# Joined stages of a graph network in shorter spans: weights extended beside the segments, the last bias added in the attention pass, empty places spread over table rows

## Chip, cores and metric

The kernel runs on one core of a Trainium2 chip. The metric is the device time of one execution in microseconds; the median of several executions counts.

## What is computed

Two layers with residual sums around them. Layer 0 is a typed graph convolution (group norm, SiLU, per-type mean over the edges, a product with a weight per type), twice. Layer 1 is graph attention, twice: first with 8 heads of 32 columns, then with one head of 256.

```python
# x: 3125 nodes x 256; 50000 edges (src, dst, type), plus one loop per node in layer 1
h = x @ W; s, d = (h * a_src).sum, (h * a_dst).sum      # per head
e = leaky_relu(s[src] + d[dst], 0.2)
alpha = softmax of e over the edges of one dst
out = segment_sum(h[src] * alpha, dst) + b
x = layernorm(x + layer0(x)); x = layernorm(x + layer1(x))
```

## The kernel before

Nodes lie in 25 blocks of 128. The edges are sorted by node into 416 chunks of 128 places (one per partition); a chunk never holds edges of two blocks, so the last chunk of a block has places without an edge, and the chunks behind the last edge have only such empty places. Each chunk's rows are fetched from a table in HBM by one indirect DMA of GpSimd, with a row number per partition (`take`). `conv_decode` and `attention_decode` write `take`; an empty place gets row 0 there.

The stages follow each other with a barrier between them, so each stage starts when the one before has ended on all engines:

- `prepare` and `typed_features` sort the edges and make the feature table of the convolution. `gather_and_add` then fetches 416 chunks (`a_rows`, L867), adds them up by a one-hot matmul (L923) and adds the result to `acc` (L641). Both are done twice (with `group_norm` between).
- `Segments.prepare` (names `seg_`) finds where nodes begin and end in the sorted list, for the maximum per node.
- `norm_and_features` (names `g_`, first use) makes the layer norm and the product with `W1`. VectorE takes spans of five blocks: `add`, `stats_of`, `normalise`. ScalarE takes the root of a span's variance and copies TensorE's transposes (`g_xt`) and products (`h`).
- `attention_pass` (names `p_`), twice. Work goes in 26 groups of 16 chunks. In turn i VectorE makes the chain of the maximum for group i (logits, four scans, two lowered scores), and between its links the 16 additions to `acc` of group i-1 (`add`, L1688) and the weighting of rows (`mix`, L1697). The order of all of it is written out by hand, on VectorE and, in `sum_rows`, on TensorE. GpSimd fetches rows three groups deep and waits only for the matmuls that free a slot.
- `finish_and_features` (names `g_`, second use) finishes layer 1's first half and makes the product with `W2`. GpSimd multiplies `h` (L1319), VectorE adds and scales in spans of five blocks (L1332, L1338) and takes two products of five out of PSUM (L1327).
- `finish_and_norm` (names `m_`) adds the last bias to x on GpSimd (L1412), finishes the second half, makes the last layer norm and stores. VectorE has L1421 (add the node's own share), L1425 (scale and add x), then the statistics.

`Projection` holds the weights of both `features` stages. Its `extend` (L1144 to L1149) makes 16 more columns of the weights from the attention vectors, so that one product gives `h` and its scores. It is called inside both stages.

## Time and profile before

| | us |
|---|---|
| median of 3 runs (2924.88 to 2926.61) | 2926.12 |
| the profiled execution | 2921.94 |
| span in its trace | 2920.1 |
| busy: TensorE, VectorE, GpSimd, ScalarE | 2265, 2174, 1812, 1351 |

The first instruction of VectorE in each stage, in us from the start of the span, shows how long each stage takes:

| stage | starts at |
|---|---|
| first `gather_and_add` | 345.8 |
| `Segments.prepare` | 1606.3 |
| `norm_and_features` | 1630.7 |
| first `attention_pass` | 1677.8 |
| `finish_and_features` | 2238.1 |
| second `attention_pass` | 2295.1 |
| `finish_and_norm` | 2858.3 |
| end of the span | 2920.1 |

Busy shares are means over stages with different limits, so the argument goes stage by stage.

### The profile page before, as it was taken

The page shows a single profiled execution, that of the slowest core. Times are in us where ns is not written, and L with a number is a line of the kernel's source. Part 1 is how long each engine was busy: PE and PEld are TensorE (multiplying, and loading weights), DVE is VectorE, ACT ScalarE, POOL GpSimd, SP SyncE. Part 2 cuts the span into 40 slices and gives each one's busy share as a digit, 9 for nine tenths or more (in the row PEclk, how much of TensorE's full clock was granted, in tenths as well). Part 3 has the DMA queues.
Part 4 walks back from the last instruction along what each step waited for, and adds up shares of the span by engine and source line. Part 5 has one row for each costly group of instructions (what it writes and reads, how often), then busy time and mean ns, then how long its engine had stood idle before and what let it go on. Part 6 is the DMA issues. An engine that isn't in the chain of part 4 may idle for free. (4 is left out here: it accounts for less than half of the span.)

```text
span 2920.1 us, 44245 instructions
## 1 busy us (share of the span) xinstructions
PE 2265.1 (78%) x9603; PEld 1429.1 (49%) x9603; DVE 2173.9 (74%) x7044; ACT 1350.7 (46%) x3213; POOL 1811.6 (62%) x1841
## 2 busy tenths in 40 slices
PE   7999666777678978777786568888885688888870
PEld 3555344444344543333333456666663566666650
DVE  8999688777766938888887656777776377777767
ACT  2777620000004345555554365666660666666533
POOL 1777377777770037777776077777772477777742
PEclk6999877777878999999999767877877777887875
DMA  2333233333343443333334154444442444444441
GB/s 81 90 90 83 87 95 105 104 104 105 105 100 106 151 132 103 104 103 104 102 104 85 57 150 130 138 138 137 131 122 25 136 135 137 131 137 139 131 66 46
DMA packets 157307, 315.87 MB, mean 108 GB/s; under 512 B 34427, under 2 KB 97254, under 8 KB 157158
## 3 DMA queue, kind: packets, MB, share of 16 engines
q0 software_dynamic: 84992, 221.88, 29.5%
q1 hardware_dynamic: 70398, 90.47, 9.0%
q10 hardware_dynamic: 1768, 1.83, 0.2%
q8 instruction: 58, 0.95, 0.1%
q14 instruction: 91, 0.75, 0.1%
HBM read 257.64 MB, written 56.23 MB: 107 GB/s over the span
## 5 line engine op out<-in xcount | busy, mean ns | idle before, releaser
L867 POOL DMA_INDIRECT a_rows<-feature_table,by_src_take x832 | 801.8, 964 | 477.3 <-issue 234.8
L1659 POOL DMA_INDIRECT p_rows<-node_table,by_dst_take x832 | 788.5, 948 | 383.7 <-issue 244.9
L923 PE MATMUL a_bank<-a_rows,a_hots 128*128 128x256 f32 x1664 | 596.0, 462 | 189.9 <-DMA a_rows<-feature_table,by_src_take 104.2
L1865 PE MATMUL p_bank<-p_rows,p_hots 128*128 128x272 f32 x1664 | 630.2, 524 | 52.9 <-DVE p_rows L1697 35.3
L923 PEld LDWEIGHTS a_bank<-a_rows,a_hots 128*128 128x128 f32 x1664 | 301.9, 216 | 442.4 <-issue 215.0
L1688 DVE TENSOR_TENSOR acc<-acc,p_bank 128x272 f32 x832 | 358.4, 431 | 205.9 <-PE p_bank L1865 136.9
L1865 PEld LDWEIGHTS p_bank<-p_rows,p_hots 128*128 128x128 f32 x1664 | 379.9, 248 | 197.5 <-DVE acc L1688 81.9
L641 DVE TENSOR_TENSOR acc<-acc,a_bank 128x256 f32 x832 | 348.2, 418 | 100.3 <-PE a_bank L923 76.8
L618 DVE TENSOR_SCALAR a_hots<-col,by_src_local,weight 128x128 f32<-128x128 f32 x848 | 300.1, 356 | 95.9 <-issue 52.1
L1066 PE MATMUL f_py<-w_sb,f_ht 128*128 128x512 f32 (+1 forms) x800 | 323.0, 546 | 6.8 <-ACT f_ht L1034 6.8
L1697 DVE TENSOR_TENSOR p_rows<-p_rows,p_p_weights 128x512 f32<-128x512 f32 x416 | 281.4, 677 | 0.1
L310 ACT ACTIVATE a_highs<-a_lanes,d_hi 128x128 f16<-128x128 f16 x416 | 166.9, 401 | 236.6 <-DVE a_chunks L304 236.3
L1027 POOL DMA_INDIRECT sorted_codes<-code_i,dest x160 | 192.4, 1203 | 118.2 <-issue 118.2
L1808 ACT ACTIVATE p_hots<-col,by_dst_local 128x128 f32<-128x128 f32 x832 | 252.8, 386 | 0.0
L1875 PEld LDWEIGHTS p_p_scores<-h,p_columns 128*128 128x128 f32 x1664 | 226.9, 212 | 33.4 <-issue 23.5
L1875 PE MATMUL p_p_scores<-h,p_columns 128*128 x1664 | 216.9, 273 | 22.6 <-ACT p_columns L1823 22.6
L745 ACT COPY a_t_each<-a_t_out 128x224 f32 (+1 forms) x28 | 9.7, 345 | 481.1 <-PE a_t_out L739 481.1
L1066 PEld LDWEIGHTS f_py<-w_sb,f_ht 128*128 128x128 f32 x800 | 149.3, 192 | 128.6 <-issue 114.4
L1833 ACT ACTIVATE p_old<-p_old,seg_goes_on 1x8 f32<-1x8 f32 x52 | 15.6, 300 | 370.9 <-DVE p_old L1776 370.9
L1050 ACT COPY f_y<-f_py 128x512 f32<-128x512 f32 x200 | 106.1, 530 | 164.7 <-PE f_py L1066 164.1
L303 DVE TENSOR_SCALAR a_lanes<-col_h,d_lane 128x128 f16<-128x128 f16 x420 | 126.4, 301 | 49.7 <-ACT acc L843 49.7
L311 ACT ACTIVATE a_lows<-a_lanes,d_lo 128x128 f16<-128x128 f16 x416 | 160.4, 386 | 0.0
(400 smaller groups left out, 3374.2 us busy)
## 6 DMA issues: line engine op xcount, KB each, us to landing
feature_table<-f_y SPq DMA_DIRECT2D x50, 896.0 KB, 4.3
p_lists<-local_rows SPq DMA_DIRECT2D x52, 512.0 KB, 4.0
a_rows<-feature_table,by_src_take POOLq DMA_INDIRECT x832, 2.7
p_rows<-node_table,by_dst_take POOLq DMA_INDIRECT x832, 2.8
node_table<-h SPq DMA_DIRECT2D x10, 660.0 KB, 3.4
w_sb<-in_L_gnn_conv_w SPq DMA_DIRECT2D x4, 896.0 KB, 8.6
sorted_codes<-code_i,dest POOLq DMA_INDIRECT x160
out<-x_sb SPq DMA_DIRECT2D x4, 640.0 KB
```

Source lines behind the costliest of these rows:

```text
L618: v.tensor_scalar(hot[:, slot, :], S.col[:, 0:P], E.local[:, bass.ds(c, 1)], weight[:, bass.ds(c, 1)], ALU.is_equal, ALU.mult).then_inc(ho ...
L641: v.tensor_tensor(part, part, banks[u % len(banks)][:, 0:width], ALU.add).then_inc(added, 1)
L867: pool.indirect_dma_start(rows[:, c % RING, :], None, table, bass.IndirectOffsetOnAxis(ap=E.take[:, c:c + 1], axis=0)).then_inc(arrived[c ...
L923: pe.matmul(banks[u % len(banks)][:, 0:CH], hot[:, u % PAIR, :], rows[:, u, :], start=True, stop=True).then_inc(done, 1)
L1027: pool.indirect_dma_start(sorted_codes, bass.IndirectOffsetOnAxis(ap=S.dest[0:ROWS, c:c + 1], axis=0), S.code_i[0:ROWS, c:c + 1], None).th ...
L1066: ins = pe.matmul(p_y[q][:, 0:n], ht[b // U % 2][:, k, b % U * P:(b % U + 1) * P], w_sb[:, k, :, :].rearrange("p t n -> p (t n)")[:, a:a + ...
L1659: pool.indirect_dma_start(rows[:, c % SLOTS, 0:HROW], None, node_table, bass.IndirectOffsetOnAxis(ap=E.take[:, c:c + 1], axis=0)).then_inc ...
L1688: v.tensor_tensor(part, part, banks[c % BANKS][:, 0:ACCW], ALU.add).then_inc(added, 1)
L1697: v.tensor_tensor(part, part, weight, ALU.mult).then_inc(mixed, 1)
L1808: ins = act.activation(part[:, k, :], S.col[:, 0:P], ACT.Abs, scale=-1.0, bias=E.local[:, c + k:c + k + 1])
L1865: pe.matmul(banks[c % BANKS][:, 0:ACCW], hot[:, c % SLOTS, :], rows[:, c % SLOTS, :], start=True, stop=True).then_inc(summed, 1)
L1875: ins = pe.matmul(p_scores[:, c * 2 * HEADS:(c + 1) * 2 * HEADS], columns[:, c, :], own_flat[:, bass.ds(at[c], 2 * HEADS)], start=True, st ...
```

## The change

- **Empty places**: `fill_up` gives an empty place the number of its own partition as row, and not row 0. It replaces the last instruction of both decodes by two.
- **Weights**: the extension of both weight matrices moves to `Segments.prepare`, where its DMAs are SP's first ones; `Projection` no longer loads or extends.
- **Spans**: `norm_and_features` takes spans of 2, 3, 5, 5, 5, 5 blocks, and puts `normalise` of a span ahead of `stats_of` of the next. `finish_and_features` adds and scales block by block, and GpSimd multiplies in the same spans. `finish_and_norm` has spans of 5, 5, 5, 5, 3, 2, and VectorE itself normalises the last two blocks.
- **Last bias**: it is added to x at the start of the second attention pass, by five instructions of VectorE from a row that TensorE spreads into PSUM; GpSimd's additions in `finish_and_norm` are gone.
- **Attention pass**: four additions and two `mix` of the last group stand ahead of the wait for the rows of this one, and TensorE's `sum_rows` are shifted to match.

```diff
+def fill_up(v, S, step, E, taken):
+    nobody = E.hi[:, 0:CHUNKS]
+    step(v.tensor_scalar(nobody, taken, 0.0, S.row[:, 0:1], ALU.is_equal, ALU.mult))
+    v.scalar_tensor_tensor(E.take[:, :], taken, -1.0, nobody, ALU.add, ALU.max)
...
-        v.tensor_scalar(E.take[:, :], tf, -1.0, 0.0, ALU.add, ALU.max)
+        fill_up(v, S, step, E, tf)
...
+SPANS = [(0, 2), (2, 5), (5, 10), (10, 15), (15, 20), (20, BLOCKS)]
...
-                F.extend(v, step)
-                for s in range(0, BLOCKS, U):
-                    if s + U < BLOCKS:
-                        add(s + U)
-                        stats_of(s + U)
-                    normalise(s)
+                for n in range(len(SPANS)):
+                    if n + 1 < len(SPANS):
+                        add(n + 1)
+                    normalise(n)
+                    if n + 1 < len(SPANS):
+                        stats_of(n + 1)
...
+                take_root(0)
+                for n, (a, z) in enumerate(SPANS):
+                    if n + 1 < len(SPANS):
+                        take_root(n + 1)
+                    for b in range(a, z):
                         act.wait_ge(F.turned, b + 1)
...
-                for s in range(0, BLOCKS, U):
-                    part = per_head(h[:, s:s + U, 0:CH])
-                    pool.tensor_tensor(part, part, wide(myself[:, s:s + U, :]), ALU.mult).then_inc(scaled, 1)
+                for a, z in SPANS:
+                    part = per_head(h[:, a:z, 0:CH])
+                    pool.tensor_tensor(part, part, wide(myself[:, a:z, :]), ALU.mult).then_inc(scaled, 1)
...
+                def finish(b):
+                    for n, (a, z) in enumerate(SPANS):
+                        if b == a:
+                            v.wait_ge(scaled, n + 1)
+                    step(v.tensor_tensor(result[:, b, :], result[:, b, :], h[:, b, 0:CH], ALU.add))
+                    part = per_head(result[:, b:b + 1, :])
+                    v.tensor_tensor(part, part, wide(total[:, b:b + 1, :]), ALU.mult).then_inc(ready, 1)
...
+                for b in range(BLOCKS + AHEAD):
+                    if b < BLOCKS:
+                        finish(b)
+                    if b >= AHEAD and on_vector(b - AHEAD):
+                        take(b - AHEAD)
...
-            @block.gpsimd
-            def _(pool):
-                pool.wait_ge(loaded, 16)
-                for s in range(0, BLOCKS, U):
-                    pool.tensor_tensor(x[:, s:s + U, :], x[:, s:s + U, :], bias_sb[:, :].unsqueeze(1).to_broadcast([P, U, CH]), ALU.add).then_inc(based, 1)
...
+LAST_SPANS = [(0, 5), (5, 10), (10, 15), (15, 20), (20, 23), (23, BLOCKS)]
...
+                a, z = LAST_SPANS[FINAL]
+                v.wait_ge(rooted, FINAL + 1)
+                step(v.reciprocal(root[:, a:z], root[:, a:z]))
+                v.wait_ge(noted, 2 * FINAL + 1)
+                for b in range(a, z):
+                    v.tensor_scalar(x[:, b, :], x[:, b, :], down[:, b:b + 1], root[:, b:b + 1], ALU.add, ALU.mult).then_inc(normed_v, 1)
...
+                if plus:
+                    v.wait_ge(bias_spread, 1)
+                    for s in range(0, BLOCKS, 5):
+                        v.tensor_tensor(x_sb[:, s:s + 5, :], x_sb[:, s:s + 5, :], p_bias.unsqueeze(1).to_broadcast([P, 5, CH]), ALU.add)
...
+                    if i >= 2:
+                        v.wait_ge(rescaled, 2 * (i - 1))
+                    add(i, 0)
+                    add(i, 1)
+                    mix(i - 1, 2)
+                    add(i, 2)
+                    mix(i - 1, 3)
+                    add(i, 3)
                     v.wait_ge(landed[i % PARTS], before[i % PARTS] + G16 * 16 * (i // PARTS + 1))
...
-                    sum_rows(i, 0, 4)
+                    sum_rows(i, 0, 7)
                     if here:
                         pe.wait_ge(logits, i + 1)
```

The turn of one group on VectorE. Before, from the turn's last `mix` (L1697) over the rescaling (L1706, L1707) into the next group's logits (L1718, L1723):

```order
L1697 TENSOR_TENSOR p_rows<-p_rows,p_p_weights 128x2x256
L1706 ISA
L1706 SCALAR_TENSOR_TENSOR acc<-p_p_chain,acc 128x256
L1707 ISA
L1707 SCALAR_TENSOR_TENSOR acc<-p_p_chain,acc 128x16
L1718 TENSOR_TENSOR p_logit<-p_rows,p_scores 128x128
L1688 TENSOR_TENSOR acc<-acc,p_bank 128x272
L1723 SCALAR_TENSOR_TENSOR p_logit<-p_logit 128x128
```

The same place of the changed kernel (L1729 is `add`, L1738 `mix`, L1771 and L1774 the logits; ISA rows set an address):

```order
L1748 SCALAR_TENSOR_TENSOR acc<-p_p_chain,acc 128x16
L1729 TENSOR_TENSOR acc<-acc,p_bank 128x272
L1729 ISA
L1729 TENSOR_TENSOR acc<-acc,p_bank 128x272
L1738 TENSOR_TENSOR p_rows<-p_rows,p_p_weights 128x2x256
L1729 ISA
L1729 TENSOR_TENSOR acc<-acc,p_bank 128x272
L1738 TENSOR_TENSOR p_rows<-p_rows,p_p_weights 128x2x256
L1729 ISA
L1729 TENSOR_TENSOR acc<-acc,p_bank 128x272
L1771 TENSOR_TENSOR p_logit<-p_rows,p_scores 128x128
```

Four additions and two `mix` that stood behind the first logit instruction, which waits for the rows, now stand ahead of it.

The start of `finish_and_features` on VectorE, before (L1144 to L1149 is `extend`, L1332 and L1338 add and scale a span):

```order
L1275 RECIPROCAL g_total<-g_total 128x200
L1144 TENSOR_TENSOR g_prod<-g_w,g_a 128x512 x2
L1146 TENSOR_REDUCE g_score<-g_prod 128x4
L1149 COPY g_w<-g_score 128x2x8 x2
L1332 TENSOR_TENSOR acc<-acc,h 128x5x256
L1338 TENSOR_TENSOR acc<-acc,g_total 128x5x256
L1332 TENSOR_TENSOR acc<-acc,h 128x5x256
L1327 COPY h<-g_h 128x272 x2
```

And in the changed kernel (L1359 adds, L1361 scales, L1354 takes a product out of PSUM):

```order
L1303 RECIPROCAL g_total<-g_total 128x200
L1359 TENSOR_TENSOR acc<-acc,h 128x256
L1361 TENSOR_TENSOR acc<-acc,g_total 128x256
L1359 TENSOR_TENSOR acc<-acc,h 128x256
L1361 TENSOR_TENSOR acc<-acc,g_total 128x256
L1359 TENSOR_TENSOR acc<-acc,h 128x256
L1361 TENSOR_TENSOR acc<-acc,g_total 128x256
L1359 TENSOR_TENSOR acc<-acc,h 128x256
L1361 TENSOR_TENSOR acc<-acc,g_total 128x256
L1354 COPY h<-g_h 128x272
```

`extend` is gone from here, and one instruction over five blocks has become five over one block each, with a product taken out of PSUM between them.

The end of `finish_and_norm` on VectorE in the changed kernel; before, the five blocks 20 to 24 were one span, and ScalarE did what L1465 does:

```order
L1455 TENSOR_SCALAR m_down<-m_stats 128x2
L1459 RECIPROCAL m_root<-m_root 128x3
L1462 RECIPROCAL m_root<-m_root 128x2
L1465 TENSOR_SCALAR x_sb<-x_sb,m_down,m_root 128x256 x2
```

## Rows read from the trace of the kernel before

**Rows 1.** The page's costliest groups: line, tiles, count, busy us, mean ns

```profile
L1688 DVE TENSOR_TENSOR acc<-acc,p_bank 128x272 f32 x832 | 358.4, 431 | 205.9 <-PE p_bank L1865 136.9
L1697 DVE TENSOR_TENSOR p_rows<-p_rows,p_p_weights 128x512 f32<-128x512 f32 x416 | 281.4, 677 | 0.1
```

**Rows 2.** Last gathers on GpSimd's timeline: start, us, operation, idle before

```profile
873.24 0.94 POOL L867 DMA_INDIRECT a_rows<-feature_table,by_src_take  x1 [0.30 <-issue]
...
1590.61 0.95 POOL L867 DMA_INDIRECT a_rows<-feature_table,by_src_take  x1 [0.30 <-issue]
...
2198.11 0.94 POOL L1659 DMA_INDIRECT p_rows<-node_table,by_dst_take  x1 [0.30 <-issue]
```

**Rows 3.** Line L1659 in the second attention pass: first and last start, landing

```profile
L1659 POOL DMA_INDIRECT p_rows<-node_table,by_dst_take x416: 942/946/1144, 2295.7 to 2815.5; - x139
...
DMA to landing us min/median/max: 2.7/2.8/4.8
```

**Rows 4.** Stretches: busy us per engine, clock, DMA share, GB/s at the end

```profile
2170.00:2180.00 10.00, 8.60 (x39) 6.42 (x39) 6.13 (x20) 3.93 (x7) 7.57 (x9) 0.73 0.43 107
...
2190.00:2195.00 5.00, 4.72 (x20) 3.64 (x19) 3.25 (x12) 0.71 (x3) 3.78 (x5) 0.67 0.92 83
```

**Rows 5.** TensorE's last gather matmuls in the two convolution passes

```profile
881.28 1.19 PE L923 MATMUL a_bank<-a_rows,a_hots 128*128 128x256 f32 x2 [0.21 <-DMA a_rows<-feature_table,by_src_take]
...
1598.42 0.67 PE L923 MATMUL a_bank<-a_rows,a_hots 128*128 128x256 f32 x2 [0.48 <-DVE a_hots L618]
```

**Rows 6.** VectorE in the first attention pass: logits of a middle and the last group

```profile
2141.54 0.29 DVE L1718 TENSOR_TENSOR p_logit<-p_rows,p_scores 128x128 f32<-128x128 f32 x1 [2.97 <-DMA p_rows<-node_table,by_dst_take]
...
2206.29 0.29 DVE L1718 TENSOR_TENSOR p_logit<-p_rows,p_scores 128x128 f32<-128x128 f32 x1 [7.08 <-DMA p_rows<-node_table,by_dst_take]
```

**Rows 7.** VectorE in the second attention pass: the last group's logits

```profile
2824.81 0.29 DVE L1718 TENSOR_TENSOR p_logit<-p_rows,p_scores 128x128 f32<-128x128 f32 x1 [8.02 <-DMA p_rows<-node_table,by_dst_take]
```

**Rows 8.** VectorE's two long waits in the segments stage

```profile
1613.75 0.59 DVE L1534 TENSOR_TENSOR seg_final<-seg_p_next,seg_code 128x416 f32<-128x416 f32 x1 [3.23 <-PE seg_p_next L1574]
...
1618.99 0.19 DVE L1539 COPY seg_first<-seg_node 128x26 f32<-128x26 f32 x1 [4.47 <-ACT seg_node L1602]
```

**Rows 9.** Norm and features, VectorE: `extend`'s products, two adds a span apart

```profile
1635.59 1.29 DVE L1144 TENSOR_TENSOR g_prod<-g_w,g_a 128x512 f32<-128x512 f32 x2 [1.11 <-DMA g_a<-in_L_gnn_att_dst]
...
1649.40 1.49 DVE L1213 SCALAR_TENSOR_TENSOR x_sb<-x_sb,acc 128x1280 f32<-128x1280 f32 x1
...
1654.94 1.48 DVE L1213 SCALAR_TENSOR_TENSOR x_sb<-x_sb,acc 128x1280 f32<-128x1280 f32 x1
```

**Rows 10.** Norm and features, ScalarE: the copy of block 5

```profile
1648.72 0.37 ACT L1258 COPY g_xt<-g_t 128x256 f32<-128x256 f32 x1
```

**Rows 11.** Finish and features, GpSimd

```profile
2239.20 12.50 POOL L1319 TENSOR_TENSOR h<-h,acc 128x1280 f32<-128x1280 f32 x5 [40.15 <-DVE acc L1273]
```

**Rows 12.** Finish and features, VectorE: `extend`'s two products

```profile
2242.75 4.44 DVE L1144 TENSOR_TENSOR g_prod<-g_w,g_a 128x512 f32<-128x512 f32 x2 [1.92 <-DMA g_a<-in_L_gnn_att_dst]
```

**Rows 13.** Finish and features, TensorE: the products of blocks 0, 3 and 8

```profile
2256.18 2.15 PE L1175 MATMUL g_h<-g_w,g_xt 128*128 128x272 f32 x4
...
2262.56 1.08 PE L1175 MATMUL g_h<-g_w,g_xt 128*128 128x272 f32 x4
...
2269.26 1.08 PE L1175 MATMUL g_h<-g_w,g_xt 128*128 128x272 f32 x4
```

**Rows 14.** The last stage, GpSimd

```profile
2861.17 15.20 POOL L1412 TENSOR_TENSOR x_sb<-x_sb,m_bias 128x1280 f32<-128x1280 f32 x5 [44.76 <-DMA m_bias<-in_L_gnn_b]
```

**Rows 15.** The last stage, VectorE: first, second and end of last span

```profile
2861.08 12.56 DVE L1421 SCALAR_TENSOR_TENSOR acc<-h,acc 128x256 f32<-128x256 f32 x5
...
2880.60 2.06 DVE L1421 SCALAR_TENSOR_TENSOR acc<-h,acc 128x256 f32<-128x256 f32 x5
...
2906.81 0.17 DVE L1433 TENSOR_SCALAR m_down<-m_stats 128x5 f32<-128x5 f32 x1
```

**Rows 16.** The last stage, ScalarE: the last normalising

```profile
2909.21 4.08 ACT L1452 ACTIVATE x_sb<-x_sb,m_root 128x256 f32<-128x256 f32 x10
```

More of the change, by code:

```diff
@@ L377, in rest @@
         step(v.tensor_copy(tf, ti))
-        v.tensor_scalar(E.take[:, :], tf, -1.0, 0.0, ALU.add, ALU.max)
+        fill_up(v, S, step, E, tf)
     return rest
@@ L1251, in _, with take_root @@
             def _(act):
[L1252 to L1256 removed]
+                def take_root(n):
+                    a, z = SPANS[n]
+                    act.wait_ge(noted, n + 1)
+                    act.activation(root[:, a:z], stats[:, a:z, 1], ACT.Sqrt, bias=S.eps[:, 0:1]).then_inc(rooted, 1)
+                take_root(0)
[3 more added lines that the diff above has]
+                    for b in range(a, z):
                         act.wait_ge(F.turned, b + 1)
@@ L1275, in weigh_self, with finish_and_features @@
     step(v.reciprocal(total[:, :, :], total[:, :, :]))
-def finish_and_features(nc, S, sem, name, acc, h, bias, w, a_src, a_dst, heads, table):
-    U = Projection.U
+def finish_and_features(nc, S, sem, name, acc, h, bias, weights, table):
+    AHEAD = 3
     own, weighed, scaled, ready, bias_loaded, bias_turned, bias_kept = (
@@ L1375, in _, with finish_and_norm @@
                         take(b)
-def finish_and_norm(nc, S, sem, name, x, acc, h, bias, out):
-    U = Projection.U
-    own, weighed, loaded, based, noted, rooted, lowered, normed, stored = (
-        sem(name + n) for n in ("own", "weighed", "loaded", "based", "noted", "rooted", "lowered", "normed", "stored"))
+LAST_SPANS = [(0, 5), (5, 10), (10, 15), (15, 20), (20, 23), (23, BLOCKS)]
+def finish_and_norm(nc, S, sem, name, x, acc, h, out):
+    own, weighed, noted, rooted, lowered, normed, normed_v, stored = (
+        sem(name + n) for n in ("own", "weighed", "noted", "rooted", "lowered", "normed", "normed_v", "stored"))
+    FINAL = len(LAST_SPANS) - 1
     with ExitStack() as ctx:
@@ L1649, in attention_pass @@
         own_flat = h[:, :, :].rearrange("p b w -> p (b w)")
+        if plus:
+            x_sb, bias = plus
+            bias_row = low[0:1, :, :].rearrange("p c h -> p (c h)")
+            bias_in, bias_spread = sem(name + "bias_in"), sem(name + "bias_spread")
+            p_bias = p_weights[:, P:P + CH]
         def slots(i):
@@ L1663, in _ @@
             def _(sp):
+                if plus:
+                    sp.dma_start(bias_row, bias.unsqueeze(0)).then_inc(bias_in, 16)
                 for g in range(NG):
@@ L1851, in _ @@
                 regs = [pe.alloc_register(f"{name}own_at{u}") for u in range(G16)]
+                if plus:
+                    pe.wait_ge(bias_in, 16)
+                    pe.matmul(p_bias, S.ones[0:1, :], bias_row, start=True, stop=True).then_inc(bias_spread, 1)
                 def sum_rows(i, a, b):
@@ L1934, in gnn @@
         S.ident_b = keep(ctx, "ident_b", [P, P], BF16)
-        S.above = keep(ctx, "above", [P, P])
         S.down = keep(ctx, "down", [P, P])
@@ L1950, in gnn @@
             by_src = Placement(nc, conv, lasting, "by_src_", 15, True)
+            S.above = keep(conv, "above", [P, P])
+            S.zeros = keep(conv, "zeros", [P, CHUNKS], FP16)
+            S.group = keep(conv, "group", [P, P])
             S.col_i = keep(conv, "col_i", [P, WIDE], INT32)
```

261 lines of the change are left out of this document (124 added, 137 removed).

## Prediction

> **What bounds the kernel now.** I read the stage table first, then GpSimd's timeline in the four gather stages, the stretches at their ends, then the chain of waits and VectorE's timeline in the short stages between. In the gather stages GpSimd sets the pace: one gather takes 0.95 us and the next starts 0.30 behind it, so 416 of them take (2815.5 - 2295.7) / 415 = 1.25 us each, 20.0 us for a group of 16 [rows 2, 3]. The change does not touch that pace, about 520 us four times, 71% of the span. What can move is the rest: what follows the last gather of a stage, and the stages without gathers.
>
> What follows the last gather is odd in the trace. A gather lands 2.8 us after its start (median) [rows 3], but the last group of the first attention pass, whose last gather starts at 2198.11 [rows 2], is taken up at 2206.29, after a wait of 7.08 us on the DMA [rows 6]. In the same stretch the DMA engines are 92% busy for 83 GB/s, where 10 us earlier they were 43% busy for 107 [rows 4]. The transfers have the same size, so a byte costs (0.92/83) / (0.43/107) = 2.8 times as much. This is where chunks come that have no edge at all, and all 128 of their places read row 0 of the table. So the reader is to see here a queue that builds up because one row is read again and again.
>
> In the stages without gathers VectorE or TensorE is the bound, and two of them show VectorE held up by GpSimd: in the last stage five instructions of VectorE take 12.56 us while GpSimd adds the bias for 15.20 us, and 2.06 us once GpSimd is done [rows 14, 15]. GpSimd's part is five instructions of 3.0 us, VectorE's first five each wait for about one of them.
>
> **Empty places.** With 128 different rows I take the landing at the usual 2.8 us.
> - First attention pass: the last group is ready at 2198.11 + 2.8 = 2200.9, against 2206.29: 5.4 us earlier [rows 2, 6].
> - Second: 2815.5 + 2.8 = 2818.3, against 2824.81: 6.5 us [rows 3, 7].
> - First convolution pass: the last matmul starts at 881.28, and could at 873.24 + 2.8 = 876.0: 5.2. At the slower clock one chunk keeps TensorE about 1.19 us of 1.25 [rows 5], so I take 4.9.
> - Second convolution pass: 1598.42 against 1590.61 + 2.8 = 1593.4; VectorE has a little more per chunk there, so I take 4.3 of the 5.0 [rows 2, 5].
> - Cost: a second instruction in each decode, on the path to the next stage. A two-input instruction of this width takes 0.59 us [rows 8], so 0.6 us each, 1.2 in all.
> Both ends: if the landing doesn't change, 0 in place of 21.1; if it does in full, 5.4 + 6.5 + 5.2 + 5.0 = 22.1. I take 21.1 - 1.2 = 19.9, since nothing but the address tells these transfers from the earlier ones.
>
> The Trainium skill speaks against this: DMA: Bandwidth & Descriptors, How a descriptor splits into AXI transactions, counts the cost of a descriptor by its size and by whether it starts on a 256 B boundary. Row 0 starts on one, and most of rows 1 to 127 of the attention's 1056 B rows do not; by that rule the spread reads would cost no less, and the sum would lack the 21.1 us. The trace's 2.8 times dearer byte at equal size is not of that rule's making, so I follow the trace and keep the rule as a rival.
>
> **Attention pass, order.** Behind the landing of the last group nothing of GpSimd is left, so VectorE's own list counts. Now it is 2238.1 - 0.9 (barrier) - 2206.3 = 30.9 us, and in the second pass 2858.3 - 0.9 - 2824.8 = 32.6 [rows 6, 7]; the two stage starts are in the stage table. Four additions and two `mix` leave it: 4 x 0.43 + 2 x 0.68 = 3.1 us by their durations [rows 1], some 2.6 where they overlap. TensorE is also ahead by as much (its sums 0 to 6 are done before the logits), which takes waits of VectorE on it out of the last turn; I allow 1.8 us for the first pass, and 3.4 for the second, which lost that much more at the slower clock. So 4.4 and 6.0 us. Bounds: 0 (the moved work is not finished before the rows land) and 8 each.
> In the middle of the pass the moved work lies in the wait for rows: the turn at 2141.54 had idled 2.97 us in it [rows 6]. Behind the waiting logits instruction VectorE has the whole turn queued; ahead of it now stand 4 x 0.35 + 2 x 0.60 = 2.6 us that wait for TensorE's sums, about 3.7 us with its pace. By adding up the turn this leaves 18.7 us of the 20.0 that GpSimd takes. It costs nothing as long as it stays under 20.0.
>
> **Segments stage.** Each `extend` is two products of 1.29 us together, a reduction and two copies, about 2.8 us [rows 9]. They lie in VectorE's waits of 3.23 and 4.47 us [rows 8]. The first may be late by its DMAs: I take 0.2 us, with bounds 0 and 2.8 (no cover). SP has six loads ahead of the lists, some 5 us later, with 17 us left to the end of the stage.
>
> **Norm and features.** `extend` and its wait leave the path (3.9 us), and the first normalised block comes about 8 us earlier. But this is not the gain. ScalarE takes the root of span n+1 ahead of the copies of span n, and that root now needs `stats_of(n+1)`, which stands behind `normalise(n)`. So the copy of block 5 waits for the statistics of blocks 10 to 14. VectorE does a span of five in 1654.94 - 1649.40 = 5.5 us [rows 9], so 15 blocks of statistics and 10 of normalising come to about 15.9 us from 1630.7: block 5 is copied at 1646.6, against 1648.72 [rows 10]. From there on TensorE needs 1.14 us a block, 5.7 a span, as VectorE does, and the rest shifts as a whole. Gain 2.1 us; bounds 0 (TensorE at its slower clock after the gaps between short spans) and 4.
>
> **Finish and features.** GpSimd is busy for 12.5 us from 2239.20 [rows 11], and VectorE's two-input instructions alternate with its instructions: the two products of `extend` took 4.44 us here and 1.29 in the other stage [rows 9, 12]. Without `extend` VectorE comes to block 0 at 2240.8. Alternating, it gets one instruction in behind each of GpSimd's, which end at about 41.5, 44.1, 46.7, 49.3 and 51.9; that is add 0, scale 0, add 1, scale 1, add 2, so block 2 is ready at 2252.6. TensorE multiplies block 0 behind the transposes of block 2, at 2253.1, against 2256.18: 3.1 us [rows 13]. Then five blocks took 2269.26 - 2262.56 = 6.7 us, since a product was taken only behind a whole span's addition; now VectorE has 0.8 us a block and 0.44 per product, so TensorE's 5.7 plus two short waits, 6.1. Over 22 blocks that is 4.4 x 0.6 = 2.7 us. Together 5.8; bounds 3 and 9.
>
> **Last bias.** Five instructions of some 1.5 us in the second attention pass, 7.5 us, behind the clearing of `acc` and in front of the first logits, which wait for the first 16 gathers (20.0 + 2.8 us); clearing ends about 7 us in. They have 15 us of cover and would cost 7.5 without it. I take 0.
>
> **Last stage.** The first span falls from 2880.60 - 2861.08 = 19.5 us to the (2906.81 - 2880.60) / 4 = 6.5 of the others: 13.0 [rows 15]. The extra span adds 0.4. Behind the last statistics ScalarE now needs 2909.21 + 4.08 - 2906.81 = 6.5 us [rows 16]; then VectorE has only two blocks, while ScalarE finishes three and five of earlier spans, 2.0 us. That is 4.5, less 0.6 for one more store at the end. Gain 16.5; bounds 13 and 18.
>
> **Sum.** 19.9 + 4.4 + 6.0 - 0.2 + 2.1 + 5.8 + 0 + 16.5 = 54.5 us. The profiled execution of 2921.94 (span 2920.1) would take 2867.4; the median of the runs is 4.2 above it, so I forecast 2926.1 - 54.5 = 2871.6 us. A measurement tells 0.2%, 5.9 us, from no change.
>
> **The rivals.**
> - *The address doesn't matter.* Then 21.1 us are lacking, and the decodes cost their 1.2: a gain of 33.4, 2892.7 us. For it: packets of one size should take one time. Against it: the 2.8 times in the stretch of the empty chunks [rows 4]. A part of it (neighbouring rows share something too) lies between. Chance 0.13.
> - *The waits come back.* TensorE stays at its slower clock through short spans and last groups. The products of block 0 took 2.15 us and those of block 3 1.08 [rows 13], so a block costs twice. The order of the pass then brings nothing (-10.4) and the spans of both features stages neither (-4): 2886 us. The Trainium skill (TensorE: Matmul & The Clock Gate, The HAM clock gate) lets the clock fall to half rate when TensorE idles; the two products of rows 13 agree. Chance 0.12.
> - *The turn outgrows GpSimd.* `sum_rows(i, 0, 7)` stands ahead of the logits' transpose on TensorE and the additions ahead of the logits. If a turn takes over 20.0 us, GpSimd waits for its slots after one group of slack, and each group adds the excess. Slower than before from 54.5 / 50 = 1.1 us of excess on, a turn of 21.1 us; at 21.5 it is 2926 + 20 = 2946 us. For it: TensorE is busy 86% of the middle stretch at a clock of 0.73 [rows 4]. Against it: 2.97 us of idle in the turn before and the same instructions. Chance 0.02; a smaller excess of some 0.3 us, 2885 us, 0.05.
> - *More than I count*: clocks and waits at the drains in its favour, 2862 us, 0.08.
>
> My forecast has 0.60. The range runs from 2861 to 2893 us, which takes in the first two rivals and leaves some 0.12 out. Faster by over 0.2%: 0.96; within: 0.02; slower: 0.02.
>
> **What would show it.** In the stretches at the four stage ends the DMA share stays near 0.4 at 107 GB/s and the last logits wait is short; else the first rival holds. GpSimd's gathers keep 1.25 us, with first to last in 519.8 us; more means the turn grew. In the last stage the first five L1444 take 2.1 us, and two blocks of L1465 end the chain. In norm and features the copy of block 5 waits for a root. In finish and features block 0's product starts 15 us behind the stage's start. I am wrong if the last group's rows still land late, or if a later stage eats what an earlier one gave.

## The result, and the profile after

| | before | changed |
|---|---|---|
| median, us (four executions each) | 2925.5 | 2871.03 |
| the profiled execution | 2921.94 | 2871.25 |
| span in its trace | 2920.1 | 2869.5 |

The ratio is 0.9832, 95% interval [0.9821, 0.9844]: 1.7% faster. The median lies 0.6 us from the forecast of 2871.6, but that is closer than the working deserves. The two medians differ by 54.5 us, as in the sum, but the two profiled executions differ by 50.7 and the ratio is worth 49 us. The kernel before happened to be profiled 4 us under its median, the changed one at its own, and one of the four changed executions took 2879.6 us. Run again later beside other kernels, the changed kernel took 2876.9 us, ratio 0.9848 [0.9835, 0.9861], 44 us. So part of the agreement is luck.

Stage by stage (first instruction of VectorE in a stage to that of the next):

| stage | before | after | gain | predicted |
|---|---|---|---|---|
| up to the first gathers | 345.8 | 347.0 | -1.1 | -0.6 |
| both convolution passes | 1260.5 | 1253.2 | 7.3 | 8.6 |
| segments | 24.45 | 24.45 | 0.0 | -0.2 |
| norm and features | 47.1 | 42.8 | 4.3 | 2.1 |
| first attention pass | 560.2 | 552.4 | 7.8 | 9.8 |
| finish and features | 57.1 | 52.6 | 4.5 | 5.8 |
| second attention pass | 563.1 | 551.5 | 11.6 | 12.5 |
| last stage | 61.9 | 45.7 | 16.2 | 16.5 |

**Stage ends.** Stretches of the changed kernel, columns as in [rows 4] (the stretch; busy us of TensorE, its weight loads, VectorE, ScalarE and GpSimd; granted clock as a share of full speed; DMA share; GB/s):

```profile
1583.00:1588.00 5.00, 4.09 (x18) 1.98 (x16) 4.77 (x17) 2.74 (x8) 3.78 (x5) 1.00 0.34 101
2183.00:2188.00 5.00, 4.02 (x25) 3.55 (x23) 3.55 (x13) 1.18 (x4) 3.78 (x5) 0.76 0.42 111
```

The DMA share at the ends, 0.92 before [rows 4], is 0.34 and 0.42. From the timeline, the last gathers and what takes them up, in the second convolution pass, then the first and the second attention pass; then where the bias is added and the last stage:

```profile
1588.68 0.95 POOL L875 DMA_INDIRECT a_rows<-feature_table,by_src_take  x1 [0.30 <-issue]
1591.58 0.67 PE L931 MATMUL a_bank<-a_rows,a_hots 128*128 128x256 f32 x2 [0.38 <-DMA a_rows<-feature_table,by_src_take]
2188.99 0.95 POOL L1698 DMA_INDIRECT p_rows<-node_table,by_dst_take  x1 [0.30 <-issue]
2191.98 0.29 DVE L1771 TENSOR_TENSOR p_logit<-p_rows,p_scores 128x128 f32<-128x128 f32 x1
2793.11 0.95 POOL L1698 DMA_INDIRECT p_rows<-node_table,by_dst_take  x1 [0.30 <-issue]
2795.80 0.29 DVE L1771 TENSOR_TENSOR p_logit<-p_rows,p_scores 128x128 f32<-128x128 f32 x1
...
2279.45 7.01 DVE L1755 TENSOR_TENSOR x_sb<-x_sb,p_p_weights 128x1280 f32<-128x1280 f32 x5
2296.37 0.29 DVE L1771 TENSOR_TENSOR p_logit<-p_rows,p_scores 128x128 f32<-128x128 f32 x1 [9.91 <-DMA p_rows<-node_table,by_dst_take]
...
2826.62 2.07 DVE L1444 SCALAR_TENSOR_TENSOR acc<-h,acc 128x256 f32<-128x256 f32 x5
2833.15 2.06 DVE L1444 SCALAR_TENSOR_TENSOR acc<-h,acc 128x256 f32<-128x256 f32 x5
2861.11 0.74 DVE L1465 TENSOR_SCALAR x_sb<-x_sb,m_down,m_root 128x256 f32<-128x256 f32 x2
```

The last group is taken up 2.99 and 2.69 us behind its last gather, where it was 8.2 and 9.3 [rows 2, 3, 6, 7]. But the row at 2191.98 carries no wait for the DMA: the rows were there and VectorE came late. The bias (7.01 us) lies in a wait of which 9.91 us are still left. The first five L1444 take 2.07 us instead of 12.56 [rows 15], and the first span 6.5.

The two features stages, from the timeline: ScalarE in norm and features, then GpSimd, VectorE and TensorE in finish and features.

```profile
1639.63 0.30 ACT L1279 ACTIVATE g_root<-g_stats,eps 128x5 f32<-128x5 f32 x1 [1.90 <-DVE g_stats L1244]
1639.84 0.35 ACT L1286 COPY g_xt<-g_t 128x256 f32<-128x256 f32 x1
1640.37 0.38 ACT L1286 COPY g_xt<-g_t 128x256 f32<-128x256 f32 x1
1640.90 0.40 ACT L1286 COPY g_xt<-g_t 128x256 f32<-128x256 f32 x1
...
2220.89 12.46 POOL L1346 TENSOR_TENSOR h<-h,acc 128x512 f32<-128x512 f32 x6 [30.95 <-DVE acc L1301]
...
2223.73 2.45 DVE L1361 TENSOR_TENSOR acc<-acc,g_total 128x256 f32<-128x256 f32 x1
2226.10 2.56 DVE L1359 TENSOR_TENSOR acc<-acc,h 128x256 f32<-128x256 f32 x1
2234.00 0.42 DVE L1359 TENSOR_TENSOR acc<-acc,h 128x256 f32<-128x256 f32 x1
...
2234.63 2.02 PE L1196 MATMUL g_h<-second_w,g_xt 128*128 128x272 f32 x4
```

Block 5's copy does wait for a root. One two-input instruction of VectorE takes 2.45 to 2.56 us beside GpSimd and 0.42 without it, as forecast.

### The profile page after: what moved, and what is told of

It is laid out like the page before. It is cut to its first block and busy times, and to the rows that moved or that the text cites. A ratio compares the mean times of both kernels' runs of the same rounds, so it can differ in the third digit from the quotient of the medians.

```text
span 2869.5 us, 44288 instructions
## 1 busy us (share of the span) xinstructions
PE 2217.8 (77%) x9605; PEld 1412.0 (49%) x9605; DVE 2185.3 (76%) x7098; ACT 1348.6 (47%) x3211; POOL 1798.5 (63%) x1837
## 5 line engine op out<-in xcount | busy, mean ns | idle before, releaser
L931 PE MATMUL a_bank<-a_rows,a_hots 128*128 128x256 f32 x1664 | 586.6, 457 | 184.2 <-DMA a_rows<-feature_table,by_src_take 88.4
L1913 PE MATMUL p_bank<-p_rows,p_hots 128*128 128x272 f32 x1664 | 595.1, 499 | 74.1 <-DVE p_rows L1738 72.4
L1729 DVE TENSOR_TENSOR acc<-acc,p_bank 128x272 f32 x832 | 358.7, 431 | 247.0 <-issue 121.8
L1913 PEld LDWEIGHTS p_bank<-p_rows,p_hots 128*128 128x128 f32 x1664 | 366.5, 240 | 189.5 <-issue 81.6
L626 DVE TENSOR_SCALAR a_hots<-col,by_src_local,weight 128x128 f32<-128x128 f32 x848 | 293.8, 348 | 96.0 <-issue 56.0
L1738 DVE TENSOR_TENSOR p_rows<-p_rows,p_p_weights 128x512 f32<-128x512 f32 x416 | 277.1, 675 | 0.1
L1923 PEld LDWEIGHTS p_p_scores<-h,p_columns 128*128 128x128 f32 x1664 | 233.2, 218 | 26.1 <-issue 17.0
L1923 PE MATMUL p_p_scores<-h,p_columns 128*128 x1664 | 223.9, 278 | 15.9 <-ACT p_columns L1868 15.9
```

What stands on the lines that cost most here:

```text
L626: v.tensor_scalar(hot[:, slot, :], S.col[:, 0:P], E.local[:, bass.ds(c, 1)], weight[:, bass.ds(c, 1)], ALU.is_equal, ALU.mult).then_inc(ho ...
L931: pe.matmul(banks[u % len(banks)][:, 0:CH], hot[:, u % PAIR, :], rows[:, u, :], start=True, stop=True).then_inc(done, 1)
L1729: v.tensor_tensor(part, part, banks[c % BANKS][:, 0:ACCW], ALU.add).then_inc(added, 1)
L1738: v.tensor_tensor(part, part, weight, ALU.mult).then_inc(mixed, 1)
L1913: pe.matmul(banks[c % BANKS][:, 0:ACCW], hot[:, c % SLOTS, :], rows[:, c % SLOTS, :], start=True, stop=True).then_inc(summed, 1)
L1923: ins = pe.matmul(p_scores[:, c * 2 * HEADS:(c + 1) * 2 * HEADS], columns[:, c, :], own_flat[:, bass.ds(at[c], 2 * HEADS)], start=True, st ...
```

## The experiments

All kernels compute the whole reference. These stage lengths, read from the profile of each, carry most verdicts (us; late: from the last gather's start to the logits that take it up):

| kernel | ratio to before | convolution | pass 1 | late | finish | pass 2 | late |
|---|---|---|---|---|---|---|---|
| before | 1 | 1260.5 | 560.2 | 8.2 | 57.1 | 563.1 | 9.3 |
| changed | 0.9832 | 1253.2 | 552.4 | 3.0 | 52.6 | 551.5 | 2.7 |
| changed, again | 0.9848 | 1251.7 | 559.4 | 10.4 | 52.9 | 554.6 | 2.8 |
| a_row0 | 0.9899 | 1261.7 | 559.6 | 8.6 | 51.7 | 561.9 | 9.4 |
| a_row1 | 0.9897 | 1261.8 | 560.5 | 11.1 | 52.9 | 560.8 | 9.4 |
| a_chunkrow | 0.9855 | 1253.8 | 558.2 | 9.1 | 51.5 | 556.6 | 7.6 |
| a_16rows | 0.9856 | 1252.7 | 552.8 | 3.6 | 53.0 | 553.2 | 3.8 |
| b_fill | 0.993 | 1251.3 | 555.2 | 2.8 | 56.6 | 556.1 | 3.2 |
| b_order | 0.9988 | 1260.9 | 560.5 | 8.6 | 56.0 | 561.4 | 9.4 |
| b_last | 0.9945 | 1261.4 | 562.8 | 8.7 | 57.3 | 561.9 | 9.3 |
| a_oldspans | 0.9842 | 1253.6 | 557.3 | 7.1 | 50.7 | 551.3 | 2.8 |
| c_vector | 0.9834 | 1252.2 | 557.2 | 6.5 | 51.1 | 552.2 | 2.8 |
| d_best | 0.9775 | 1252.9 | 552.8 | 2.9 | 41.5 | 552.6 | 2.8 |
| e_final | 0.9802 | 1251.8 | 558.5 | 7.0 | 42.0 | 554.4 | 5.9 |

### The address of the empty places

```diff
-    step(v.tensor_scalar(nobody, taken, 0.0, S.row[:, 0:1], ALU.is_equal, ALU.mult))
+    # a_row0: 0.0, a_row1: 1.0, a_16rows: S.group_row[:, 0:1] (p / 8) in place of S.row[:, 0:1]
+    # a_chunkrow: row c for the empty places of chunk c
+    step(v.scalar_tensor_tensor(nobody, taken, 0.0, S.col[:, 0:CHUNKS], ALU.is_equal, ALU.mult))
```

> The changed kernel with one thing undone: an empty place reads row 0 again (its two decode instructions stay). Theory, one row read by all 128 places of a chunk is what made the last transfers dear: the last groups land late again by 5.2 and 6.6 us in the attention passes and by 5.1 and 4.9 us in the convolution passes, 21.8 us together, so 2871.0 + 21.8 = 2892.8 us, with the DMA share back at 0.8 to 0.95 at the four stage ends. Rival, the address doesn't matter and the waits went away by the new order of the passes: 2871 us and a DMA share of 0.4.

> As the changed kernel, but every empty place reads row 1. Row 1 of the attention table starts 1056 B behind row 0, which is not a multiple of 256 B; row 0 does start on one. Theory, one shared row is dear whichever it is: 2892.8 us, as with row 0. Rival, row 0 itself is the dear one (its place in memory): 2871 us. Second rival, alignment counts: in the attention passes dearer than with row 0, over 2895 us.

> As the changed kernel, but the 128 places of chunk c all read row c when they are empty, so that each chunk has a row of its own. It tells whether the sharing inside one transfer or the sharing between transfers is dear. Theory, inside one transfer: 2892.8 us, as with row 0. Rival, one row asked for by many transfers in a row is dear, and a new row for each chunk cures it: 2871 us. Halfway (2876 to 2888) would say that both count.

> As the changed kernel, but the empty places of 8 neighbouring partitions share a row: 16 rows per chunk, row p / 8 for partition p. Theory, the price grows with the number of requests for one row that are under way at a time, so 8 in place of 128 leave little of it: 2871 to 2874 us, DMA share 0.4 to 0.5 at the stage ends. Rival, any repeated read of one row costs the full price: 2892.8 us. In between, some 2882 us, if neighbouring places go through one engine and the repetition inside an engine is what costs.

Medians 2893.0, 2892.3, 2880.4 and 2877.7 us. The same stretch at the end of the second convolution pass (0.34 at 101 GB/s in the changed kernel, above), from row 0, row 1, a row per chunk and 16 rows:

```profile
1583.00:1588.00 5.00, 3.06 (x12) 1.48 (x12) 3.36 (x13) 2.08 (x6) 3.78 (x5) 1.00 0.92 76
```

```profile
1583.00:1588.00 5.00, 3.09 (x13) 1.48 (x12) 3.35 (x13) 2.38 (x8) 3.79 (x4) 1.00 0.90 86
```

```profile
1583.00:1588.00 5.00, 4.16 (x18) 1.98 (x16) 4.43 (x17) 2.71 (x9) 3.78 (x5) 1.00 0.48 102
```

```profile
1583.00:1588.00 5.00, 4.17 (x18) 1.97 (x16) 4.76 (x17) 2.77 (x8) 3.78 (x4) 1.00 0.32 105
```

Row 0 brings the loss back (2893.0 against 2892.8 expected), and row 1 costs as much, so the price is on sharing and not on row 0. Against the changed kernel's stretch a byte costs (0.92/76) / (0.34/101) = 3.6 times as much with row 0, 3.1 with row 1, 1.4 with a row per chunk, 0.9 with 16 rows. So 128 places of one transfer on a row of their own are only 1.4 times dearer; the high price comes when the transfers behind each other also ask for that row. With 8 places a row nothing shows, though there all transfers share the same 16 rows. What fits all four is the number of reads of one row that are under way together, which was not varied by itself. The expectation that one transfer's sharing costs the full price fell, and its rival, that a new row for each chunk cures it, nearly held, whatever the median says. With a row per chunk the convolution part takes 1253.8 us (1251.3 to 1253.6 with spread rows, 1261.7 with row 0). Its last matmul starts at 1592.22, 3.7 us behind the last gather (1588.51), where it was 2.9 in the changed kernel and 8.3 with row 0. And both attention passes take up the last group with no wait for the DMA, the first one here:

```profile
1592.22 0.67 PE L931 MATMUL a_bank<-a_rows,a_hots 128*128 128x256 f32 x2
2198.07 0.28 DVE L1771 TENSOR_TENSOR p_logit<-p_rows,p_scores 128x128 f32<-128x128 f32 x1
```

The 9.1 and 7.6 us by which they are late are VectorE's, from slow turns (next section). So the median of 2880.4, halfway as the expectation had it for "both count", is not the price of the rows; its executions of 2875 to 2882 us lie within those of the changed kernel (2871 to 2882 over both its runs). The same holds for the 2877.7 us with 16 rows (2873 to 2882; expected 2871 to 2874). The rule that I kept as a rival does not show here: row 1 of the 1056 B rows starts off a 256 B boundary, and in the second attention pass the last logits are 9.4 us late with either row. It is the Trainium skill's (DMA: Bandwidth & Descriptors, How a descriptor splits into AXI transactions), which counts a descriptor by its size and its 256 B alignment. In the first pass row 1's 11.1 us are no transfer: VectorE waited for no DMA there.

```diff
-        v.tensor_scalar(E.take[:, :], tf, -1.0, 0.0, ALU.add, ALU.max)
+        fill_up(v, S, step, E, tf)     # b_fill: alone, on the kernel before
```

> The kernel before with one part of the change alone: empty places spread over 128 rows. With the run of the order alone (0 and 1.8 us in the two passes) it completes the square of the two parts. Theory, each part is worth what it is worth with the other: the convolution part of the program takes 1253.2 us (before 1260.5), the first attention pass 555.0 (560.2 less the 5.2 us of the late landing), the second 556.5 (563.1 less 6.6), 18 us together with the decodes' 1.1, a ratio of 0.9938. Rival, the rows' address is worth the whole gain of the attention passes and the new order nothing: 552.4 and 551.5 us, 25.7 us together, 0.991.

Measured 2901.8 us, ratio 0.993 [0.9914, 0.9947]. The last rows in its first attention pass:

```profile
2187.05 0.95 POOL L1667 DMA_INDIRECT p_rows<-node_table,by_dst_take  x1 [0.30 <-issue]
2189.83 0.29 DVE L1726 TENSOR_TENSOR p_logit<-p_rows,p_scores 128x128 f32<-128x128 f32 x1 [0.77 <-DMA p_rows<-node_table,by_dst_take]
```

The passes fall by 5.0 and 7.0 us and the convolution part by 9.2, against 5.4, 6.5 and 9.2 (less a decode of 0.6) predicted. This part of the change is worth what the prediction said, with no other part present.

### The order of the attention pass

```diff
-                    sum_rows(i, 0, 4)      # b_order: the change's order of both engines, on the kernel before
+                    sum_rows(i, 0, 7)
```

> The kernel before with one part of the change alone: the new order inside the attention pass. Theory: what follows the last logits shrinks from 30.9 to about 26.8 us in the first pass and from 32.6 to about 27.1 us in the second, 9.6 us together (the prediction said 10.4), a ratio of 0.9967. The rows still land late. Rival, the order only helps once the rows land early: no change, 1.000. Second rival, the turn outgrows the 20.0 us of GpSimd and each pass gets longer: over 1.000, with the last gather more than 520 us behind the first.

Ratio 0.9988 [0.9978, 0.9998]: 3.5 us, a third of what was expected. The passes gain -0.2 and 1.8 us. The drain (last logits to the next stage) does shrink, from 31.8 to 29.8 and from 33.5 to 29.8, but the last gather comes 521.5 us behind the first instead of 519.7. The square with b_fill: with spread rows the passes take 555.2 and 556.1 in the old order. In the new one they take 552.4, 552.8, 557.2, 557.3 and 559.4 (mean 555.8), and 551.3 to 554.6 (mean 552.6), over the five kernels with that order and harmless rows. So the new order is worth -0.6 and 3.5 us, 2.9 in all and not 10.4. The first of the two rests on one profile of b_fill against a spread of 7 us; the 3.5 us of b_order as a whole (0.6 to 6.4 by its interval) say the same.

Why the first pass varies by 7 us is read from its turns, each a stretch from one group's logits to the next group's. The granted clock is the mean over the turn of two levels, 1.0 (2.4 GHz) and 0.5 (1.2 GHz). Of before:

```profile
1800.90:1823.52 22.62, 20.29 (x71) 15.58 (x72) 15.00 (x45) 8.81 (x20) 17.00 (x18) 0.61 0.43 119
2082.42:2100.70 18.28, 15.48 (x76) 11.78 (x75) 14.80 (x46) 11.90 (x26) 13.71 (x16) 0.87 0.47 137
```

Of the changed kernel:

```profile
1733.30:1756.90 23.60, 21.63 (x78) 16.76 (x78) 15.20 (x46) 11.79 (x25) 17.95 (x19) 0.64 0.47 125
2114.21:2133.70 19.49, 15.75 (x77) 11.97 (x76) 14.91 (x46) 12.65 (x27) 14.78 (x16) 0.84 0.48 134
```

> The changed kernel itself, once more, on the same chip as the run beside it. Theory: its first attention pass is not 552.4 us in every execution, but between 552 and 557.5 as slow turns fall early or late; the median is 2871 to 2875 us, a ratio to before of 0.982 to 0.984. Rival, the first pass is always 552.4 us and the median 2871.

Of the changed kernel, run again (0.9848; its first pass took 559.4 us):

```profile
1970.78:1994.79 24.01, 21.70 (x78) 16.70 (x78) 15.21 (x46) 12.54 (x27) 18.22 (x20) 0.64 0.46 132
2073.48:2097.09 23.61, 21.64 (x78) 16.75 (x78) 15.20 (x46) 10.22 (x19) 17.96 (x19) 0.64 0.41 115
2097.09:2116.41 19.32, 15.47 (x76) 11.72 (x76) 14.90 (x45) 14.52 (x34) 14.62 (x16) 0.82 0.52 156
```

and, from its timeline, the last gather and the last logits:

```profile
2183.77 0.95 POOL L1698 DMA_INDIRECT p_rows<-node_table,by_dst_take  x1 [0.30 <-issue]
...
2194.15 0.29 DVE L1771 TENSOR_TENSOR p_logit<-p_rows,p_scores 128x128 f32<-128x128 f32 x1
```

Now and then TensorE is granted only 0.52 to 0.70 for a turn, is busy for about 90% of it, and the turn takes 22.2 to 24.5 us instead of GpSimd's 20.0. VectorE is then some 2 to 4 us behind the rows. A turn that begins and ends late, with no wait for rows, at a clock of 0.82 and more, took 18.0 to 19.9 us in the old order (median of 18 such turns 18.6) and mostly takes 19.3 to 19.8 in the new one (median of 257 turns 19.5). So the lateness is made up by some 1.4 us a turn before and by 0.5 now. A slow turn in the last seven to ten of a pass is still unpaid at its end, as here, where three of them (turns 14, 15 and 20 of 25) leave the last logits 10.4 us behind the last gather with no wait for the DMA. The third row of the view says why the turn grew: VectorE is busy for 14.90 us of it, as before (14.80). What came are waits, such as this one of the changed kernel, at the first addition of a turn. It is for a sum that TensorE can only start behind the weighting before it, and the logits instruction no longer covers it. The first row is the sum on TensorE, the second the addition (the view names no releaser for its 1.55 us):

```profile
2129.16 2.61 PE L1913 MATMUL p_bank<-p_rows,p_hots 128*128 128x272 f32 x5 [1.34 <-DVE p_rows L1738]
2130.50 0.44 DVE L1729 TENSOR_TENSOR acc<-acc,p_bank 128x272 f32 x1 [1.55 <-issue]
```

The expectation for the repeated run (552 to 557.5) had the kind of error right and its size too small. Turns of 22 us and more, the last turn of each pass left out, are also more frequent: 5 in the six passes of before, b_fill and b_last, 49 in the 18 passes with the new order. There the second turn is slow in all 18; the others make 1.7 a pass against 0.8. Why TensorE gets the low clock more often there was not settled.

```diff
+                    mix(i - 1, 2)                       # d_best: ahead of the first addition
...
                     add(i, 0)
                     add(i, 1)
-                    mix(i - 1, 2)
+                    mix(i - 1, 3)
                     add(i, 2)
-                    mix(i - 1, 3)
...
                     sum_rows(i, 7, 9)
+                    find_scores(i + 1, 0, at)           # was behind sum_rows(i, 11, 14)
...
-            return b % F.U < 2                          # ScalarE takes every product
+            return False
...
+                            step(v.tensor_tensor(part, part, wide(myself[:, a:z, :]), ALU.mult))   # GpSimd's, on VectorE
```

> The changed kernel with two new edits. In the attention pass one weighting of rows stands ahead of the first addition of a turn, which covers 0.7 us of a wait on TensorE, and TensorE finds the first half of the next scores while it waits for the segment ends, and no longer ahead of the peaks' transposition. In finish and features VectorE does GpSimd's multiplication, a span at a time, and ScalarE takes every product out of PSUM. Theory: a turn with TensorE at its full clock falls from 19.4 to 18.7 us or less, so that the lateness of a slow turn is made up in four turns and not in ten, and the last logits of both passes wait for the rows alone: 552 us or less and 551.5 us or less. Finish and features: first product 7.5 us behind the stage's start, five blocks in 6.1 us, 45.5 us in all (now 52.6). Together 7 us off the changed kernel's 2871, 2864 us, a ratio of 0.979 to 0.980. Rival, the lateness comes from the slow clock alone and the covered wait only moves to another place: turns stay at 19.3 us or more and the passes between 551 and 557. Second rival, ScalarE with three instructions a block becomes the bound of finish and features: 50 us or more.

2857.2 us, ratio 0.9775 [0.9759, 0.9791], the fastest of all. Two of its turns:

```profile
1974.38:1993.60 19.22, 15.72 (x76) 12.11 (x75) 15.07 (x45) 12.76 (x28) 14.64 (x16) 0.83 0.47 137
2071.34:2092.05 20.71, 16.79 (x81) 12.80 (x80) 15.19 (x45) 13.49 (x28) 15.67 (x17) 0.89 0.48 137
```

The late turn falls to 18.9 to 19.3 us (median 19.1) and not to 18.7, between the theory and the rival: not all of the covered wait is gained. Both passes were near their best (552.8, 552.6), but this is one profile of each. Its gain is in finish and features, below.

```diff
+                    at_last = i == NG - 1               # e_final: new order in the last turn alone
+                        for name, n in last if at_last else first:
```

> The changed kernel with finish and features as in the last run (all on VectorE and ScalarE, 41.5 us), and in the attention passes the order of before in all turns but the last one, which keeps the new order. Theory, the new order is worth something only behind the last rows (4.1 and 5.5 us of drain) and costs 0.5 to 1 us of slack in every turn ahead of them: turns with TensorE at its full clock go back to 18.0 to 18.7 us, the last logits wait for the rows alone in both passes, and a pass takes 555.2 - 4.1 = 551.1 us and 556.1 - 5.0 = 551.1 us in every execution (the changed kernel: 552.4 to 557.3 and 551.3 to 553.2). The whole is 2871 - 11.1 - 1.3 - 0.4 = 2858 us by the first profile, and 2 to 4 us under that against other executions of the changed kernel, a ratio to before of 0.976. Rival, the drain is only short because the turns ahead of it were in the new order too: passes of 555 and 556 us and a ratio of 0.979.

2866.0 us, ratio 0.9802 [0.9788, 0.9816]: slower than d_best, and the theory fell. The last two logits of its first pass:

```profile
2166.64 0.29 DVE L1762 TENSOR_TENSOR p_logit<-p_rows,p_scores 128x128 f32<-128x128 f32 x1 [2.03 <-DMA p_rows<-node_table,by_dst_take]
2190.85 0.28 DVE L1762 TENSOR_TENSOR p_logit<-p_rows,p_scores 128x128 f32<-128x128 f32 x1
```

One turn before the end VectorE still waited for rows; the turn that has both its own additions and the early ones of the next took 24.2 us (23.1 in the second pass), and the logits came 4 and 3 us later behind the last gather than in d_best. Moved work is not gone: in one turn it must fit beside all the rest.

### The spans, and GpSimd's part

```diff
-SPANS = [(0, 2), (2, 5), (5, 10), (10, 15), (15, 20), (20, BLOCKS)]
+SPANS = [(0, 5), (5, 10), (10, 15), (15, 20), (20, BLOCKS)]     # a_oldspans, with the old loops of both stages
```

> The changed kernel with the spans of the two joined stages as before (five blocks each, statistics ahead of the normalising, a span added and scaled whole), while the extension of the weights stays in the segments stage. Theory, nearly all of the gain of these stages is the extension that left them: norm and features takes 43.2 us (now 42.8, before 47.1) and finish and features 52.6 (now 52.6, before 57.1), so about 2871.5 us. Rival, the short spans carry it, as the prediction had it for finish and features: norm and features 44.5 or more, finish and features 55 to 57 us, 2875 to 2879 us.

2874.9 us, ratio 0.9842 [0.9822, 0.9862]. Norm and features took 43.1 us (42.8 changed, 47.1 before) and finish and features 50.7 (51.5 to 53.0 in kernels with short spans, 57.1 before). Its finish and features, VectorE, then TensorE's first product:

```profile
2226.22 3.54 DVE L1357 TENSOR_TENSOR acc<-acc,h 128x1280 f32<-128x1280 f32 x1 [0.87 <-POOL h L1345]
2229.80 3.52 DVE L1363 TENSOR_TENSOR acc<-acc,g_total 128x1280 f32<-128x1280 f32 x1
...
2234.84 2.18 PE L1196 MATMUL g_h<-second_w,g_xt 128*128 128x272 f32 x4
```

Five blocks cost VectorE 7.1 us in two instructions beside GpSimd, while single blocks cost some 2.5 us an instruction. Without GpSimd an instruction over five blocks takes 1.48 us and one over a single block 0.42 (1.48 in c_vector, below; 0.42 in the changed kernel, above), so the wait is about 2 us an instruction, whatever its length. The stage starts at 2222.57, so the first product is 12.3 us behind it, against 14.9 with short spans. What the two stages gained is the extension that left them; the short spans are worth 0.3 us in the one and cost 1 to 2 in the other.

```diff
-                    pool.tensor_tensor(part, part, wide(myself[:, a:z, :]), ALU.mult).then_inc(scaled, 1)     # c_vector: on VectorE
+                        if b == min(a + 2, z - 1) and n + 1 < len(SPANS):
+                            take_root(n + 1)            # behind the third copy of a span
```

> The changed kernel with two edits: in finish and features VectorE multiplies h by the node's own weight itself, a span at a time, and GpSimd does nothing there; in norm and features ScalarE takes the root of the next span behind the third copy of this one and not ahead of the first. Theory, two-input instructions of VectorE are slow only while GpSimd works beside them: the first product of finish and features starts 7.5 us behind the stage's start (now 14.9), VectorE needs 1.2 us a block against TensorE's 1.2, and the stage falls from 52.6 to about 45.5 us; norm and features falls by 1.7 us to 41.1. Together 8.8 us: 2862 us. Rival, VectorE becomes the bound with a third two-input instruction per block (1.45 us a block): the stage takes 50 us or more and the whole 2868 or more.

2875.6 us, ratio 0.9834 [0.9804, 0.9864], no gain over the changed kernel. Norm and features took 43.6 us, 0.8 more: the root was not what held it. Finish and features took 51.1: the first product came 7.5 us behind the start, as expected, but five blocks took 7.6 us, with the wait of the first row once in each five (the second row is GpSimd's old multiplication, on VectorE):

```profile
2239.21 0.44 DVE L1347 COPY h<-g_h 128x272 f32<-128x272 f32 x1 [1.34 <-PE g_h L1196]
...
2240.71 1.48 DVE L1352 TENSOR_TENSOR h<-h,acc 128x1280 f32<-128x1280 f32 x1
```

VectorE, now with 6.3 us of work per five blocks, stood still for the products it had to take. So the rival's 50 us and more came about, but by that wait and not by VectorE's work alone. With those given to ScalarE as well (d_best) TensorE's products come without a gap:

```profile
2227.11 2.02 PE L1196 MATMUL g_h<-second_w,g_xt 128*128 128x272 f32 x4
2229.35 1.14 PE L1196 MATMUL g_h<-second_w,g_xt 128*128 128x272 f32 x4
2230.55 1.08 PE L1196 MATMUL g_h<-second_w,g_xt 128*128 128x272 f32 x4
2231.69 1.08 PE L1196 MATMUL g_h<-second_w,g_xt 128*128 128x272 f32 x4
```

The first is 7.55 us behind the stage's start (2219.56), the others 1.14 apart, and the stage takes 41.5 us, 11.1 less than in the changed kernel and 4 less than expected. The rival that ScalarE would become the bound (50 us or more) fell.

### Last bias and last stage

```diff
+                    for s in range(0, BLOCKS, 5):       # b_last: these and the new last stage, on the kernel before
+                        v.tensor_tensor(x_sb[:, s:s + 5, :], x_sb[:, s:s + 5, :], p_bias.unsqueeze(1).to_broadcast([P, 5, CH]), ALU.add)
```

> The kernel before with one part of the change alone: the last bias added in the second attention pass, and the new spans of the last stage. Theory: the last stage falls from 61.8 to 45.7 us and the second attention pass stays at 563.2 us, 16.1 us together, a ratio of 0.9945. Rival, the five additions are paid in the pass: it grows by 7.5 us and the gain is 8.6 us, 0.997.

2907.9 us, ratio 0.9945 [0.9928, 0.9961]. The last stage took 45.6 us (61.9 before) and the pass 561.9 (563.1 before): the bias is hidden, and this part alone is worth 16 us by the ratio.

## Why the prediction came out as it did

- **Empty places, 19.9 us**: right. Alone they gave 9.2, 5.0 and 7.0 us. The address was the cause, and the runs add that it is the sharing of a row: dear in full only where transfers that follow each other also ask for the same one. The 1.2 us for the decodes can't be told: the first stage varied from 343.2 to 347.2 us over the kernels.
- **Attention order, 10.4 us**: the step that failed. "It costs nothing as long as it stays under 20.0" took the turn as one number. The turn grew by waits where I had counted durations (19.3 to 19.8 us, not 18.7), and turns at the low clock need the slack that is left. Shown are the longer turn, the unpaid lateness and the value of about 3 us. The drain itself shrank by 4.0 and 5.4 us (4.1 and 4.0 against b_fill) for 4.4 and 6.0 forecast. The rival of a turn that outgrows GpSimd had the place right and the condition wrong: it bites without the mean exceeding 20.0. The rival of the slower clock had part of it too, in turns granted 0.52 to 0.70, but not in finish and features, where the products of the changed kernel follow each other at 1.14 us within a span, as before.
- **Segments, -0.2**: 0.0. Both extensions lie in the waits, which shrank from 3.23 [rows 8] to 0.34 us on the DMA and from 4.47 to 1.73.
- **Norm and features, 2.1**: 4.3. Block 5's copy came where I put it (15.3 us behind the start; predicted 15.9), but the rest did not "shift as a whole" at 1.14 us a block. While ScalarE waited for the root, TensorE had turned the next blocks, and the first copies of a span follow each other in 0.53 us. The 4.0 us belong to the extension, not to the spans.
- **Finish and features, 5.8**: 4.5, and put down to the wrong cause. The mechanism of alternating instructions, block 0's product (14.9 us; "15") and 6.1 us for five blocks were right. The 2.7 us counted from the last were 1.4 from block 3 to 23 (24.2 us against 25.6): before, only three of the longer gaps lay there. What I missed is that a long instruction of VectorE waits no more often than a short one, so cutting them into blocks costs most just there, and that the first product would have come at 12.3 us without the cut. The Trainium skill (SBUF — State Buffer, Who interferes with whom) says that a VectorE instruction with two inputs in SBUF contends with a GpSimd instruction that reads SBUF; 0.42 us alone against 2.45 beside GpSimd agrees.
- **Last bias 0, last stage 16.5**: 0 and 16.2.

The errors partly cancelled: -7.5 us in the order, +2.2 in norm and features, -1.3 in finish and features; and the forecast was set from a median that lay 4 us above the profile it was worked out on.

## What to carry to other kernels

Give padding entries of a gather different rows; 16 for 128 are enough, and one row per transfer, another for each, already saves most. When work is moved within a pipelined turn, count the waits it uncovers, and compare the slack with how far and how often the slowest turn falls behind. A stage in which VectorE and GpSimd both have two-input work is better run on VectorE alone, with ScalarE taking the products, than cut into smaller pieces.

## What the hardware showed unexpectedly

Reads of one shared row by indirect DMAs cost 3.1 to 3.6 times the usual DMA time per byte, and 1.4 times where only the places of one transfer share it. A two-input instruction of VectorE waited about 2 us beside GpSimd, over one block (2.45 us against 0.42) as over five (3.54 against 1.48). TensorE's granted clock fell to 0.52 to 0.70 over a whole turn in which it was busy for about 90%; such turns of 22 us and more came 2.7 times per pass in the new order and 0.8 times in the old one. What in the order brings it on is open.
